# Graph network kernel: the scaling of x3 ahead of its split, from VectorE to ScalarE in the full steps

## The diff under test

In the full steps VectorE no longer scales the four tiles of a half of x3 into `rest`. It makes a second small shift, -mean * drstd, and ScalarE computes drstd * x3 + dshift into `rest`, in two pieces: one ahead of the first widened tile of agg3, the other behind it, and both ahead of the copy of agg1's first bank. VectorE then splits `rest` into its parts as before. In the last step (`o.base` is NB - 1) all stays with VectorE.

```diff
+        dshift = sb("dshift", [P, T], F32)
+        dshift_made = sem("dshift_made")
@@ ScalarE
+            def scale_x3(o, k):
+
+                left = rest[:, :].rearrange("p (t d) -> p t d", d=D)
+                act.wait_ge(dshift_made, o.count(2, k + 1))
+                for j in range(4):
+                    t = 4 * k + j
+                    ins = act.activation(left[:, j, :], x3[:, t, :], ACT.Identity, bias=dshift[:, t:t + 1],
+                                         scale=drstd[:, t:t + 1])
+                ins.then_inc(split3, 1)
+
                 if kind == "full":
                     widen(kind, g, "agg1", range(T))
+                    scale_x3(o, 0)
                     widen(kind, o, "agg3", [0])
+                    scale_x3(o, 1)
                     take_sums("agg1", g, agg1T, [0])
                     widen(kind, o, "agg3", [1, 2])
                     take_sums("agg1", g, agg1T, [1])
@@ VectorE, split_x3
-                for j in range(4):
-                    t = 4 * k + j
-                    ins = dve.tensor_scalar(left[:, j, :], x3[:, t, :], meanvar[:, 2, t, 1:2], drstd[:, t:t + 1],
-                                            ALU.subtract, ALU.mult)
-                ins.then_inc(split3, 1)
+                if o.base < NB - 1:
+                    dve.scalar_tensor_tensor(dshift[:, ts], meanvar[:, 2, ts, 1], -1.0, drstd[:, ts], ALU.mult, ALU.mult)\
+                        .then_inc(dshift_made, 1)
+                else:
+                    for j in range(4):
+                        t = 4 * k + j
+                        ins = dve.tensor_scalar(left[:, j, :], x3[:, t, :], meanvar[:, 2, t, 1:2], drstd[:, t:t + 1],
+                                                ALU.subtract, ALU.mult)
+                    ins.then_inc(split3, 1)
                 dve.wait_ge(split3, o.count(6, 3 * k + 1))
                 split_half(parts3, k, left, split3, o, 6, 3 * k + 1)
```

## The computation

```python
x = _layernorm(x + _L0_gnn_ref(x, adj, ...))   # softmax attention over all nodes
x = _layernorm(x + _L1_gnn_ref(x, adj, W, b))  # mean over neighbours, W, leaky relu
x = _layernorm(x + _L2_gnn_ref(x, adj, W, a))  # four-head masked attention over neighbours
x = _layernorm(x + _L3_gnn_ref(x, adj, B))     # the one below

def _L3_gnn_ref(H, A, B):
    A1 = A + jnp.eye(N)
    d = jax.lax.rsqrt(jnp.sum(A1, axis=-1))
    A_norm = A1 * d[:, :, None] * d[:, None, :]
    return jnp.matmul(jnp.matmul(A_norm, H), B)
```

## Baseline

| | |
|---|---|
| median of 3 runs | 848.73 us (846.71 to 849.99) |
| the profiled execution | 849.45 us, span 847.7 us |
| TensorE matmul busy | 809.0 us (95% of the span) |
| VectorE busy | 706.7 us (83%) |
| ScalarE busy | 617.9 us (73%) |
| GpSimd busy | 296.6 us (35%) |
| granted TensorE clock, mean | 0.985 |

### Profiler output for the unedited kernel

How to read it: one execution, slowest core, us unless ns; L and a number is a source line. 1 busy time by engine, 2 the same in 40 slices (tenths; PEclk the granted TensorE clock), 3 DMA queues, 4 the chain that set the end, 5 groups by cost and what they waited for, 6 DMA issues and landing times.

```text
span 847.7 us, 25406 instructions
## 1 busy us (share of the span) xinstructions
PE 809.0 (95%) x10860; PEld 676.8 (80%) x10875; DVE 706.7 (83%) x1639; ACT 617.9 (73%) x736; POOL 296.6 (35%) x309
## 2 busy tenths in 40 slices
PE   7987999999999999999999999999999999996895
PEld 3765799867997689977998679976898779983894
DVE  5438786999879987998979898799879989796985
ACT  3755786787859875787768787588858877677862
POOL 0222441346214432326313362144323263135502
PEclk9998999999999999999999999999999999999898
DMA  7942226480488426391474903784263912750110
GB/s 278 184 110 57 66 85 103 75 177 1 126 103 136 115 62 115 61 192 51 126 103 80 171 3 127 100 148 103 66 117 55 191 51 76 103 102 26 51 29 25
DMA packets 167136, 83.69 MB, mean 99 GB/s; under 512 B 136656, under 2 KB 153808, under 8 KB 167024
## 3 DMA queue, kind: packets, MB, share of 16 engines
q1 hardware_dynamic: 159488, 66.87, 38.7%
q0 software_dynamic: 7392, 14.68, 9.9%
q10 hardware_dynamic: 144, 0.52, 0.2%
HBM read 58.85 MB, written 4.33 MB: 75 GB/s over the span
## 4 chain that ended last, share of the span: by engine, by line
PE 83%; DVE 10%; ACT 4%; issue 2%; POOL 1%; DMA 0%; POOLq 0%; DVEq 0%; ACTq 0%
PE ring L1335 18%; PE ring L1265 14%; PE Z L1299 13%; PE ring L1312 11%; PE Z L1352 10%; PE ring L1259 3%; PE ring L1368 3%; PE ring L1200 2%; ACT steps L685 2%; PE ring L1186 2%; PE ring L1218 1%; PE ring L1191 1%; DVE cmat L872 1%; DVE meanvar L893 1%; PE Z L1211 1%
## 5 line engine op out<-in xcount | busy, mean ns | idle before, releaser
L685 ACT ACTIVATE steps<-sjrow,steepsi 128x1024 bf16<-128x1024 f32 x256 | 274.4, 1138 | 93.1 <-DVE cmat L872 70.2
L872 DVE TENSOR_TENSOR cmat<-steps,adj 128x1024 f16<-128x1024 bf16 x184 | 153.8, 880 | 39.6 <-PE ring L1335 21.4
L1299 PEld LDWEIGHTS Z<-vv,probs 128*128 128x128 f32 x1024 | 123.1, 192 | 21.4 <-issue 17.2
L1335 PE MATMUL ring<-vparts,cmat 128*128 128x66 bf16 x4224 | 134.7, 193 | 0.0
L1335 PEld LDWEIGHTS ring<-vparts,cmat 128*128 128x128 f16 x4224 | 133.3, 97 | 0.2
L1265 PE MATMUL ring<-qT,xT 128*128 128x512 f32 x256 | 125.9, 615 | 0.6 <-DVE smax L819 0.6
L1299 PE MATMUL Z<-vv,probs 128*128 128x129 f32 x1024 | 123.4, 275 | 0.0
L507 POOL TENSOR_SCALAR vareps<-meanvar 128x4 f32<-128x4 f32 x64 | 14.7, 229 | 255.3 <-DVE meanvar L893 255.3
L701 ACT ACTIVATE probs<-ring 128x1024 f32<-128x1024 f32 x64 | 65.3, 1020 | 46.0 <-PE ring L1265 37.8
L1312 PE MATMUL ring<-vparts,adj 128*128 128x132 bf16 x1536 | 94.0, 222 | 0.0
L1312 PEld LDWEIGHTS ring<-vparts,adj 128*128 128x128 f16 x1536 | 93.3, 96 | 0.1
(11 more groups left out here) (136 smaller groups left out, 1315.6 us busy)
## 6 DMA issues: line engine op xcount, KB each, us to landing
sjrow<-sj_rows SPq DMA_DIRECT2D x31, 512.0 KB, 4.1
adj<-in_adj_dram POOLq DMA_DIRECT2D x14, 1024.0 KB, 11.0
cmat<-in_adj_dram SPq DMA_DIRECT2D x8, 512.0 KB, 7.6
x<-in_x_dram SPq DMA_DIRECT2D x8, 512.0 KB, 4.2
out_dram<-x SPq DMA_DIRECT2D x16, 256.0 KB, 2.4
xT<-in_xT_dram SPq DMA_DIRECT2D x7, 512.0 KB, 4.8
adjT<-adj SPq DMA_TRANSPOSE x64, 3.4
cmat<-adj SPq DMA_TRANSPOSE x56, 4.5
```

The costliest lines, as they stand in the source:

```text
L685: act.activation(steps[:, n % STEPS, :], sjrow[:, h % 2, :], ACT.Relu, bias=steepsi[:, t, h:h + 1], scale=STEEP).then_inc(step_made, 1)
L872: dve.tensor_tensor(c_of[:, t, :], steps[:, n % STEPS, :], adjs[o.parity][:, t, :], ALU.min)\
L1299: last = pe.matmul(zq[:, q, 0:D + 1], probs[:, n % 2, j, q * P:(q + 1) * P], vv[:, kt, :], start=kt == 0 and q % 2 == 0, stop=kt == T - 1, ...
L1335: last = pe.matmul(s[:, jt, 0:VW], c_of[:, t, jt * P:(jt + 1) * P], vparts[:, t, h, part, :], start=t == 0 and part == 0, stop=t == T - 1 ...
```

## On the chip

The edit cost 6.0% of the run time.

The kernel after takes 901.02 us (median of 5, 898.55 to 902.2) against 848.73 us: ratio 1.0605, 95% interval 1.0583 to 1.0627. It is 52 us slower, and outside the range of the prediction.

What follows compares the result with a forecast made beforehand. TensorE was taken to bound the kernel; 4.75 us per full step, 5.2 where VectorE comes later, over seven steps (7 x 4.9) gave about 34 us more: 883 us, range 873 to 895.

Steps and rivals of the forecast that it cites:

- What bounds the kernel, and the direction: Whole span: TensorE bounds, busy 95%, no idle time to absorb delay; slower 0.95, same 0.03, faster 0.02.
- The hold of the copy: Full steps, agg1's first bank: copy behind both scalings ends at 261.6 us, TensorE's product with the weights begins 4.45 us later.
- the later copy of agg3's bank: Full steps, behind agg1's copy: widened tiles move by 5 us, agg3's first bank is copied about 0.3 us later still.
- VectorE's cast and subtraction: Between the two scalings: VectorE's work on the first half takes 1.2 us, to 259.05 us, before the second half's shifts.
- both waits: ScalarE's scalings wait for VectorE's shifts: first half's at about 256.2 us, second half's at 259.35 us.
- TensorE was taken to run at full speed behind the hold: TensorE's matmuls after the copy of agg1's first bank: only their later start was counted, no slower matmuls.
- the delay was taken to end with the hold: Rest of a full step: 4.75 us of delay, or 5.2 where VectorE comes later; no term for VectorE meeting GpSimd.

## Review

### Why the prediction was wrong

The main cause, stated outright: ScalarE takes its work in order, and the change put two scalings, each waiting for VectorE, ahead of the copy that TensorE needs, the one of the first PSUM bank of agg1, layer 1's aggregation. TensorE's wait for it rose from 0.8 to 29.3 us over the span, and this standstill set off two more losses, a lower clock (TensorE's busy time 809.0 to 821.1 us) and a collision of VectorE with GpSimd (TensorE's wait for a cast 2.8 to 11.9 us). The forecast of 883 us left both out. The kernel took 901.02 us against 848.73.

- **What bounds the kernel, and the direction.** That TensorE is the bound and has no idle time to give was right, as was "slower". VectorE was relieved of 1.12 us per half of x3, and this bought next to nothing: TensorE's wait for VectorE's parts of x3 fell from 2.1 to 1.6 us.
- **The hold of the copy.** The forecast put it at 4.45 us in the step read from the trace, and 4.75 with the later copy of agg3's bank; 34 us in all. The trace after has a wait of 4.02 us in that step, 3.21 to 4.58 in the others, and 28.5 us more than before in seven steps. The forecast's 0.3 us per step for a later copy of agg3's bank did not come: TensorE waited 1.6 us over the span for these copies, before and after. With the two side effects taken out (products of no use in the hold, GpSimd's addition behind the cast) the kernel took 879.98 us, 31 us over before. So this term was about right, a little too large. (One reading in it was slightly off: VectorE's cast and subtraction took 1.15 us from 257.24, not 1.2 from 257.20; nothing hangs on it.)
- **What the hold is made of.** With eight activations of the same size at the same places that wait for nobody, the kernel took 868.44 us, and TensorE's wait was 12.9 us. So under half of the 29.3 us is ScalarE's added work; most of the rest is ScalarE standing for VectorE's shifts, 14.9 us: 10.6 for those of the first half of x3, which wait for x3's statistics, and 4.3 for those of the second half, which VectorE makes behind its split of the first. The forecast had both waits in its sum. With one of the two scalings left to VectorE the wait was 14.4 us and the time 875.87 us.
- **The step that failed: TensorE was taken to run at full speed behind the hold.** Behind the 4.02 us standstill the granted clock was 0.66 and then 0.50, the lower of its two levels (1.2 of 2.4 GHz), and eight matmuls took 1.69 us instead of 1.05. TensorE's busy time grew from 809.0 to 821.1 us for the same work, of which some 10 to 12 us are the clock's. The forecast priced the standstill and nothing behind it. With 18 products of no use run in the hold the clock stayed 1.00 there and the kernel took 887.33 us, 13.7 less. The Trainium skill, "TensorE: Matmul & The Clock Gate", section "Part 1: The HAM clock gate (the 'warmup' mystery)", says that the throttled state is the default and activity releases it; by that rule a standstill can cost slow work behind it as well. The traces agree: the clock was 1.00 in this stretch before, fell to 0.50 behind each of the seven holds of 3.21 to 4.58 us, and was 1.00 with the hold filled.
- **The other step that failed: the delay was taken to end with the hold, and its effect on the order of VectorE and GpSimd was put at nothing.** Behind the hold of the step read, ScalarE's copy of q came 11.94 us later than before, VectorE's normalization of x2 only 11.32 (both with the delays of the steps ahead in them). Before, q was ready at 270.88 us, while VectorE was still normalizing x2, so the cast of q followed at once, and GpSimd's addition of bv to x0, which waits for that normalization, started 0.22 us behind it; the cast took 0.68 us. After, VectorE was done with x2 at 282.70 us and q was ready only at 282.82. So the addition was free first: the cast started 0.01 us behind it and took 2.89 us, which is about the addition's 2.35 us plus its own work. TensorE waited 9.1 us more for such casts over the span. With the addition held back until the cast was done no cast of q took over 0.694 us, and the wait was 2.6 us. The Trainium skill, "SBUF — State Buffer", section "Who interferes with whom", describes this as an exclusive lock on a port pair that VectorE and GpSimd share, kept for a whole instruction by the one that issues first; both orders are seen in the two traces here: the cast took 2.89 us with the addition first, and the addition 2.68 us instead of 2.35 with the cast first.
- **A loss taken away alone gave less than its rows.** Taking away the slow cast alone (GpSimd's addition held back) cut TensorE's wait for it by 9.3 us but the time by only 5 (896.11). TensorE, when earlier at the copy, only stood longer: its wait rose from 29.3 to 32.1 us and its busy time to 825.0. Filling the hold alone gave 13.7 us (887.33), both 21 (879.98); the gap between 21 and the sum of the two gains is within the scatter of the runs.
- **Where the copy stands.** With the copy between the two scalings the kernel took 883.22 us: better than 901, yet still 35 us over before. Splitting one long wait into two shorter ones gave back part of the clock's loss (it fell in three of seven steps, busy time 814.5 us) and part of the wait (17.2 us instead of 29.3). The cost is the work and the hand-overs in this stretch of ScalarE, not the copy's place alone.

A collision of VectorE with GpSimd could have been read from the trace before. There VectorE's product at 248.69 us took 1.52 us instead of 0.43, beside a GpSimd addition that had started earlier:

```profile
248.27 1.65 POOL L558 TENSOR_TENSOR cmat<-cmat,ident 128x768 f16<-128x768 f16 x1 [19.44 <-DMA cmat<-adj]
...
248.69 1.52 DVE L961 TENSOR_TENSOR small<-small,rgat 128x256 f32<-128x256 f32 x1
```

It ended at 250.2 us, 0.3 us behind GpSimd's instruction.

What stays open: in which steps the clock falls can't be told from the length of the standstill alone. With the copy between the scalings it fell behind waits of 2.01, 2.09 and 2.51 us and held behind one of 2.16. In the profiled execution with one half scaled by ScalarE it held behind all seven, 1.54 to 2.16 us, and yet other executions of that same kernel had a lower mean clock (0.982 to 0.984 against 0.988).

### What to carry to other kernels

Before moving work to an engine with idle time, look at what that engine does next for the bounding engine: here 1.64 us of scaling and a wait for VectorE, twice in a step, stood in front of a 0.6 us copy on which TensorE hung, and the waits cost more than the work (of the hold, 12.1 us came with the same work free of waits, 16.4 more with them). When a forecast has the bounding engine stand still for microseconds, add what follows: the slower clock behind it (here 10 to 12 us on top of 28.5), and each pair of instructions on VectorE and GpSimd that the new timing lets meet (9 us). A side effect taken away alone may return less than its rows say, because the time runs into the wait that remains.

### What the runs showed of the hardware

- The granted clock fell to 0.50 behind each of seven standstills of 3.21 to 4.58 us in the kernel after. With the copy between the scalings it fell behind standstills of 2.01, 2.09 and 2.51 us and stayed 1.00 behind others of 1.28 to 2.16 us. With the hold of some 4 us filled by products that nobody reads it stayed 1.00.
- With GpSimd's addition started 0.01 us ahead, VectorE's cast took 2.89 us; started 0.22 us ahead of the addition it took 0.68 us, and the addition 2.68 us instead of 2.35.
